# A graph network kernel: the message stage on one in-place ring of eight groups, attention with longer distances between its steps

### Which function is being tuned?

```python
xl = _layer_norm(x, ln_g, ln_b)                      # message stage: norm of every row ...
deg = segment_sum(ones, col); dinv = rsqrt(max(deg, 1))
norm = dinv[row] * dinv[col]                         # ... and its 1/sqrt(degree)
out = segment_sum((xl @ gcn_w)[row] * norm, col) + gcn_b + xl @ rs_w + rs_b
x = LN(x + leaky(batch_norm(out)))                   # x1

h = relu(LN(x @ W1 + b1))                            # embedding
ef = concat([h[row], h[col]])                        # attention
edge_weights = sigmoid(relu(ef @ We1 + be1) @ We2 + be2)
aggr = segment_sum(edge_weights * h[row], col)
gate = sigmoid(concat([h, aggr]) @ Wg + bg)
return LN(x + LN(gate * aggr + (1 - gate) * h))
```

### Which lines change?

In the message stage `x_in` and `y_out` become one buffer `rows` of eight groups, which the applies overwrite in place. A load waits for the store of the group eight before it to have landed, and no longer for the applies; stores are issued six iterations behind the loads instead of three. The applies no longer wait for a store. The small buffers stay four deep (`% KEPT`), and all engines' loops of that stage are unrolled eight wide instead of four. In attention the product `pairs` and its `rectify` move one iteration later, `dot` and `weigh` one, and `sum_rows` two (with `keep` and `differ`); all that follows moves two later, to the store. Buffers stay as they are.

```diff
+    DEEP, KEPT = 8, 4
-        x_in = m.sb("x_in", [P, RING, GROUP, D])
-        y_out = m.sb("y_out", [P, RING, GROUP, D])
+        rows = m.sb("rows", [P, DEEP, GROUP, D])
...
                 def load(s):
-                    if late(s, RING):
-                        sp.wait_ge(act_applied, s.u - RING + 1)
-                        sp.wait_ge(pool_applied, s.u - RING + 1)
-                    sp.dma_start(by_quarter(x_in[:, s.slot]), X[s.u]).then_inc(x_loaded[s.slot], 16)
+                    if late(s, DEEP):
+                        sp.wait_ge(y_stored[s.slot], s.lap * 16)
+                    sp.dma_start(by_quarter(rows[:, s.slot]), X[s.u]).then_inc(x_loaded[s.slot], 16)
 
                 def store(s):
                     sp.wait_ge(act_applied, s.u + 1)
                     sp.wait_ge(pool_applied, s.u + 1)
-                    sp.dma_start(Y[s.u], by_quarter(y_out[:, s.slot])).then_inc(y_stored[s.slot], 16)
-
-                over_units(sp, groups, [(0, load), (3, store)], RING)
+                    sp.dma_start(Y[s.u], by_quarter(rows[:, s.slot])).then_inc(y_stored[s.slot], 16)
+
+                over_units(sp, groups, [(0, load), (6, store)], DEEP)
...
                 def apply(s):
                     act.wait_ge(offset_ready, s.u + 1)
-                    if late(s, RING):
-                        act.wait_ge(y_stored[s.slot], s.lap * 16)
                     for t in range(ON_ACT):
-                        last = act.activation(y_out[:, s.slot, t, :], x_in[:, s.slot, t, :], ACT.Identity, bias=offset[:, s.slot, t:t + 1],
-                                              scale=inverse[:, s.slot, 0, t:t + 1])
+                        last = act.activation(rows[:, s.slot, t, :], rows[:, s.slot, t, :], ACT.Identity, bias=offset[:, s.slot % KEPT, t:t + 1],
+                                              scale=inverse[:, s.slot % KEPT, 0, t:t + 1])
...
-                    over_units(sp, units, [(1, load_rel), (2, load), (4, load_hT), (4, load_keep), (AHEAD + 13, load_x1), (AHEAD + 23, store)], RING)
+                    over_units(sp, units, [(1, load_rel), (2, load), (5, load_hT), (6, load_keep), (AHEAD + 15, load_x1), (AHEAD + 25, store)], RING)
...
-                        (3, dot), (5, gates), (1, turn_edges), (7, turn_n1), (3, sum_rows), (1, pairs)]), RING)
+                        (4, dot), (7, gates), (1, turn_edges), (9, turn_n1), (5, sum_rows), (2, pairs)]), RING)
...
-                        (3, weigh), (5, squash), (1, copy_edges), (14, lambda s: apply1(s, 0)), (7, copy_n1), (14, lambda s: apply1(s, 1)),
-                        (22, lambda s: apply2(s, 0)), (1, rectify), (22, lambda s: apply2(s, 1))]), RING)
+                        (4, weigh), (7, squash), (1, copy_edges), (16, lambda s: apply1(s, 0)), (9, copy_n1), (16, lambda s: apply1(s, 1)),
+                        (24, lambda s: apply2(s, 0)), (2, rectify), (24, lambda s: apply2(s, 1))]), RING)
```

More of the change, by code:

```diff
@@ L650, in make_messages @@
         edges = m.ps("edges", [P, 2, 512])
-        x_loaded, y_stored = m.sems("x_loaded", RING), m.sems("y_stored", RING)
+        x_loaded, y_stored = m.sems("x_loaded", DEEP), m.sems("y_stored", DEEP)
         (ones_ready, hot_ready, edges_counted, degree_ready, measured, totalled, gapped, squared, scaled, widened, packed_ready,
@@ L670, in store @@
                     sp.wait_ge(pool_applied, s.u + 1)
-                    sp.dma_start(Y[s.u], by_quarter(y_out[:, s.slot])).then_inc(y_stored[s.slot], 16)
-                over_units(sp, groups, [(0, load), (3, store)], RING)
+                    sp.dma_start(Y[s.u], by_quarter(rows[:, s.slot])).then_inc(y_stored[s.slot], 16)
+                over_units(sp, groups, [(0, load), (6, store)], DEEP)
                 for slot, q in enumerate(y_stored):
-                    sp.wait_ge(q, len(range(slot, groups, RING)) * 16)
+                    sp.wait_ge(q, len(range(slot, groups, DEEP)) * 16)
             @block.vector
@@ L686, in run @@
                         for t in range(piece * each, (piece + 1) * each):
-                            last = dve.bn_stats(stats[:, s.slot % 2, t, :], x_in[:, s.slot, t, :])
+                            last = dve.bn_stats(stats[:, s.slot % 2, t, :], rows[:, s.slot, t, :])
                         if piece == PIECES - 1:
@@ L692, in total @@
                 def total(s):
-                    b, c = s.slot % 2, s.slot
+                    b, c = s.slot % 2, s.slot % KEPT
                     dve.wait_ge(measured, s.u + 1)
@@ L731, in pack @@
                     dve.wait_ge(widened, s.u + 1)
-                    dve.tensor_tensor(packed[:, b, 0], packed[:, b, 1], totals[:, s.slot, 1], ALU.mult).then_inc(packed_ready, 1)
+                    dve.tensor_tensor(packed[:, b, 0], packed[:, b, 1], totals[:, s.slot % KEPT, 1], ALU.mult).then_inc(packed_ready, 1)
                 def one_hot(s):
@@ L745, in invert @@
                         dve.wait_ge(pool_applied, s.u - 3)
-                    dve.reciprocal(inverse[:, s.slot], of_group(k["roots"], s)).then_inc(inverted, 1)
+                    dve.reciprocal(inverse[:, s.slot % KEPT], of_group(k["roots"], s)).then_inc(inverted, 1)
                 def shift(s):
                     dve.wait_ge(inverted, s.u + 1)
-                    dve.scalar_tensor_tensor(offset[:, s.slot], totals[:, s.slot, 0], -0.5, inverse[:, s.slot, 0],
+                    dve.scalar_tensor_tensor(offset[:, s.slot % KEPT], totals[:, s.slot % KEPT, 0], -0.5, inverse[:, s.slot % KEPT, 0],
                                              ALU.mult, ALU.mult).then_inc(shifted, 1)
-                    dve.tensor_copy(of_group(k["dinv"], s), inverse[:, s.slot, 1])
+                    dve.tensor_copy(of_group(k["dinv"], s), inverse[:, s.slot % KEPT, 1])
                 def lift(s):
                     dve.wait_ge(shifted, s.u + 1)
-                    dve.tensor_tensor(offset[:, s.slot], offset[:, s.slot], inverse[:, s.slot, 1], ALU.add).then_inc(offset_ready, 1)
+                    dve.tensor_tensor(offset[:, s.slot % KEPT], offset[:, s.slot % KEPT], inverse[:, s.slot % KEPT, 1], ALU.add).then_inc(offset_ready, 1)
                 def program(counted, first):
@@ L761, in program @@
                                              (0, measure(1)), (2, lift), (1, widen), (0, measure(2)), (1, pack),
-                                             (0, measure(3))] + first, RING)
+                                             (0, measure(3))] + first, DEEP)
                 dve.memset(ones[:], 1.0).then_inc(ones_ready, 1)
@@ L777, in apply @@
                     act.wait_ge(offset_ready, s.u + 1)
-                    if late(s, RING):
-                        act.wait_ge(y_stored[s.slot], s.lap * 16)
                     for t in range(ON_ACT):
-                        last = act.activation(y_out[:, s.slot, t, :], x_in[:, s.slot, t, :], ACT.Identity, bias=offset[:, s.slot, t:t + 1],
-                                              scale=inverse[:, s.slot, 0, t:t + 1])
+                        last = act.activation(rows[:, s.slot, t, :], rows[:, s.slot, t, :], ACT.Identity, bias=offset[:, s.slot % KEPT, t:t + 1],
+                                              scale=inverse[:, s.slot % KEPT, 0, t:t + 1])
                     last.then_inc(act_applied, 1)
-                over_units(act, groups, [(1, root), (2, apply)], RING)
+                over_units(act, groups, [(1, root), (2, apply)], DEEP)
             @block.gpsimd
@@ L790, in apply @@
                     pool.wait_ge(offset_ready, s.u + 1)
-                    if late(s, RING):
-                        pool.wait_ge(y_stored[s.slot], s.lap * 16)
                     pool.sem_inc(passed, 1)
                     for t in range(ON_ACT, GROUP):
-                        last = pool.tensor_scalar(y_out[:, s.slot, t, :], x_in[:, s.slot, t, :], inverse[:, s.slot, 0, t:t + 1],
-                                                  offset[:, s.slot, t:t + 1], ALU.mult, ALU.add)
+                        last = pool.tensor_scalar(rows[:, s.slot, t, :], rows[:, s.slot, t, :], inverse[:, s.slot % KEPT, 0, t:t + 1],
+                                                  offset[:, s.slot % KEPT, t:t + 1], ALU.mult, ALU.add)
                     last.then_inc(pool_applied, 1)
-                over_units(pool, groups, [(2, apply)], RING)
+                over_units(pool, groups, [(2, apply)], DEEP)
             @block.tensor
@@ L819, in _ @@
                     pe.wait_ge(ones_ready, 1)
-                    over_units(pe, groups, [(0, count)], RING)
+                    over_units(pe, groups, [(0, count)], DEEP)
 def add_messages(nc, k, y, sums, chunks, edge_net=None):
@@ L1883, in _ @@
                     pool.wait_ge(rows_clear, 1)
-                    over_units(pool, units, [(1, gather), (AHEAD + 15, scale)], RING)
+                    over_units(pool, units, [(1, gather), (AHEAD + 17, scale)], RING)
             @block.tensor
@@ L2182, in _ @@
```

(6 more changed lines are left out.)

### What does the profiler show before the change?

The page is one execution under the profiler, slowest core; times in us unless marked ns, Lnnn a source line. Parts: engine busy times, 40 slices in busy tenths (PEclk is TensorE's granted clock), DMA queues, the critical chain, the costliest instruction groups (busy, mean ns, idle before and its releaser), DMA issues. The chain is left out here.

```text
span 3867.5 us, 89198 instructions
## 1 busy us (share of the span) xinstructions
PE 3141.1 (81%) x19833; PEld 2378.0 (61%) x19833; DVE 3208.9 (83%) x10124; ACT 2567.1 (66%) x5605; POOL 2448.0 (63%) x2399
## 2 busy tenths in 40 slices
PE   0011112999999995999999998999999999999993
PEld 0011111666666664888888886777777777777772
DVE  3877774777777777888888883799999999999997
ACT  0025665566665553888888885477887878878777
POOL 2014444777777773787878785566666666667662
PEclk9999999999999996999999998999999999999996
DMA  2037776777777774888888885567777777777773
GB/s 59 4 109 258 261 260 217 216 231 232 233 233 221 216 219 162 300 300 297 298 298 298 297 298 202 181 210 228 233 229 233 234 227 234 227 232 233 228 231 115
DMA packets 492578, 869.36 MB, mean 225 GB/s; under 512 B 71082, under 2 KB 99256, under 8 KB 492364
## 3 DMA queue, kind: packets, MB, share of 16 engines
q1 hardware_dynamic: 452124, 813.78, 64.5%
q0 software_dynamic: 38752, 53.67, 5.7%
q10 hardware_dynamic: 1600, 0.80, 0.1%
HBM read 584.09 MB, written 309.39 MB: 231 GB/s over the span
## 5 line engine op out<-in xcount | busy, mean ns | idle before, releaser
L1870 POOL DMA_INDIRECT att_rows<-h,att_slot_src x588 | 700.9, 1192 | 217.4 <-issue 145.8
L1110 POOL DMA_INDIRECT conv_rows<-messages,conv_slot_src x588 | 616.7, 1049 | 201.6 <-issue 174.3
L1879 POOL TENSOR_TENSOR att_scaled<-att_n1n,k_g_row 128x512 f32<-128x512 f32 x196 | 250.7, 1279 | 290.8 <-ACT att_n1n L1998 277.2
L795 POOL TENSOR_SCALAR msg_y_out<-msg_x_in,msg_inverse,msg_offset 128x128 f32<-128x128 f32 x196 | 162.6, 842 | 374.9 <-DVE msg_offset L757 374.9
L1197 ACT ACTIVATE conv_own_x<-conv_y_in,k_roots 128x128 f32<-128x128 f32 x784 | 250.3, 390 | 184.6 <-DMA conv_y_in<-messages 183.8
L1998 ACT ACTIVATE att_n1n<-att_n,att_small,att_guess 128x128 f32<-128x128 f32 x784 | 339.6, 484 | 2.5 <-DVE att_small L2173 2.5
L2011 ACT ACTIVATE att_out_sb<-att_n,att_small,att_guess 128x128 f32<-128x128 f32 x784 | 338.7, 486 | 1.2 <-DVE att_small L2173 1.1
L811 PE MATMUL msg_edges<-msg_ones,msg_hot 96*128 96x1 bf16 x588 | 46.9, 172 | 325.5 <-DVE msg_hot L738 325.5
L1473 POOL TENSOR_SCALAR emb_x_out<-emb_mixed,emb_small 128x128 f32<-128x128 f32 x392 | 222.3, 575 | 136.1 <-DVE emb_small L1437 136.1
L1482 POOL TENSOR_TENSOR emb_x_biased<-emb_x_out,k_bt_row 128x512 f32<-128x512 f32 x196 | 249.1, 1271 | 72.7 <-DVE emb_x_out L1446 71.3
L1032 DVE TENSOR_TENSOR conv_hot<-c_lane,k_slot_rel 128x384 f32<-128x384 f32 x196 | 109.4, 558 | 205.3 <-PE conv_sum_ps L212 205.3
(11 more groups left out here) (219 smaller groups left out, 10062.9 us busy)
## 6 DMA issues: line engine op xcount, KB each, us to landing
msg_x_in<-in_x SPq DMA_DIRECT2D x49, 1024.0 KB
messages<-msg_y_out SPq DMA_DIRECT2D x49, 1024.0 KB, 5.1
conv_y_in<-messages SPq DMA_DIRECT2D x196, 256.0 KB
conv_scale_in<-scale_rows SPq DMA_DIRECT2D x196, 256.0 KB, 3.7
outT<-conv_o_out SPq DMA_DIRECT2D x196, 256.0 KB, 3.9
emb_x_in<-in_x SPq DMA_DIRECT2D x196, 256.0 KB
emb_o_in<-outT SPq DMA_DIRECT2D x196, 256.0 KB, 2.9
x<-emb_x_biased SPq DMA_DIRECT2D x196, 256.0 KB
```

The lines of the kernel that those rows point to most:

```text
L1110: pool.indirect_dma_start(out=rows[:, s.slot, t, :], out_offset=None, in_=y, in_offset=bass.IndirectOffsetOnAxis(ap=slot_src[:, s.slot, t: ...
L1870: pool.indirect_dma_start(out=rows[:, s.slot, c, :], out_offset=None, in_=h, in_offset=bass.IndirectOffsetOnAxis(ap=slot_src[:, at:at + 1] ...
L1879: pool.tensor_tensor(scaled[:, b], n1n[:, b], k["g2_row"][:].unsqueeze(1).to_broadcast([P, TILES, D]), ALU.mult).then_inc(scaled_ready, 1)
```

### What were the times without the change?

| | before |
|---|---|
| median time | 3853.07 us |
| profiled execution, its own time | 3869.26 us |
| span of the profile | 3867.5 us |
| TensorE / VectorE / ScalarE / GpSimd busy | 81% / 83% / 66% / 63% |
| message stage: first and last start of an apply on ScalarE | 262.9 and 647.1 us |
| message loads and stores | 49 each, 1024.0 KB each |
| message store, issue to landing | 5.1 us, median |
| attention | from about 2,480 us to the end |

### What was expected?

The prediction took the DMA to become the message stage's limit, with TensorE and VectorE nearly always busy in attention. Sum: 3853 - 55 (message stage) + 2 (attention, net) = 3800 us, range 3775 to 3834 us.

### Faster or slower?

Run time went up by 2.2%.

The changed kernel takes 3933.45 us (median of 4 runs, 3931.87 to 3937.45) against 3851.99 us for the kernel before: a ratio of 1.0215, 95% interval 1.0197 to 1.0232, or 81 us more. The profiled execution took 3937.45 us, its span is 3935.7 us.

The account below looks back on a forecast made before the run.

Parts of the forecast that it names:

- The message stage is held back by load and store being issued on one event; parted, it runs into the DMA: Message stage: bursts leave the DMA idle; parting loads from stores makes DMA the limit, 336 us instead of 391, 55 less.
- the DMA's share: Message stage: the DMA engines' busy share rises from 0.79 to 0.92, giving 306 GB/s instead of 263.
- VectorE, said to need 290 us, would not end last against a DMA of 336 us: Message stage: without load waits VectorE needs 74% of the stage, 290 us, so it does not end last.
- More distance in attention can return only TensorE's 0.4% of gaps: Attention: more distance between stages returns only the 0.4% that TensorE idles, some 5 us of 1,300.
- Against it stand only two more iterations to fill and drain, net 2 us lost in attention: Attention: two more fill and drain iterations, about 4 us each in the drain, cost up to 8 us; net 2 lost.
- The way to a slower time was sought in the message stage (loads and stores queueing at 263 GB/s): Message stage gains nothing from mixed loads and stores, attention pays its 8 us and more: 3864 us; slower, chance 0.04.

### Why was the prediction wrong?

The forecast was 3800 us, faster; the kernel took 3933.45 us against 3851.99.

**The main cause.** In attention, GpSimd gathers edge rows into a ring of eight units and may gather unit s only when the sums of unit s-8 are done. The change moved the sums two iterations later, from a lag of 6 to one of 8 (counting the three iterations by which the gathers run ahead of the rest), and left the gather at 1 and the ring at eight. The sums that a gather needs now end one iteration ahead of it instead of three. GpSimd came to wait for them (209.0 us in 700), its three gathers and the multiplication behind them slipped later, and the 1.3 us multiplication no longer ran beside VectorE's batch-norm statistics, which keep their pace, but beside instructions most of which read two buffers in SBUF; one of them stood still until it ended, beside each of 86 multiplications. VectorE was already 99% busy, so its hold-up, 1.45 us a unit instead of 0.54, went straight into the time: a unit (four tiles, 196 in all) took 7.94 us instead of 7.06, 171 us in all. With the gather alone one iteration later the changed kernel took 3766.08 us, 0.9708 of the kernel before; with the multiplication replaced by a memset, which reads nothing, it took 3766.69 us with the wait for the sums still there; and with the old distances, a stricter wait of the gather alone, with no step moved, cost attention 176 us.

**Step by step.**

- *The message stage is held back by load and store being issued on one event; parted, it runs into the DMA.* Right in kind: VectorE's load waits (66.9 us in 260) were gone. Too small in size: a share of 0.92 and 306 GB/s, 55 us less, were forecast; the profile showed 1.03 and 352 GB/s, and the stage ended 98 us earlier. So the term mis-sized here is the DMA's share. That VectorE, said to need 290 us, would not end last against a DMA of 336 us failed with it: from first to last apply the stage took 286.8 us, and VectorE was busy for 99.50 of 100 us.
- *More distance in attention can return only TensorE's 0.4% of gaps.* Too small, too: with the gather moved one iteration later, TensorE had no gap, a unit took 6.98 us instead of 7.06, and attention from first to last dots took 1361.5 us instead of 1377.2, 15.7 us less where 5 were forecast as the most. Where the part beyond TensorE's gaps comes from is not shown.
- *Against it stand only two more iterations to fill and drain, net 2 us lost in attention.* This is the step that failed and turned the sign: attention lost 178 us. The drain grew by 6.5 us, as allowed for. But the distances were taken as slack throughout, while they also use up rings: the one from the gather to the sums spans eight slots, and the change took two of the three iterations left in it. The busy rows of TensorE and VectorE can't show this; the lags of gather and sums against the ring's length do.
- *The way to a slower time was sought in the message stage (loads and stores queueing at 263 GB/s).* That stage did the opposite. No rival looked at GpSimd in attention, whose busy share there was 69%.

**Beside the main cause.** TensorE's granted clock in attention was 0.94 instead of 1.00 after the change. In that stretch TensorE also stood idle for 21.6 of 350 us. The clock was back at 1.00 both with the gather moved and with the memset; how much of the 171 us it adds was not separated. Convolution ran 13 us shorter in the profiled execution after the change than before; over the traces of all eight kernels it took 775 to 825 us with no edit of its own, and why stays open.

**Whether the message ring's gain is seen hung on luck.** With the message ring and the old distances in attention the kernel took 3900.99 us, 1.006 of before, since VectorE's attention loop then lay where its code is loaded again in every lap of eight units; 398 waits that are never executed, put ahead of it, brought 3796.49 us, 0.9742. So the message ring alone is worth 2.6%. In the changed kernel the loop happened to lie well (no instruction packet from 2800 to 3500 us), so this didn't add to its loss.

### What carries over to other kernels?

Before a step is moved later in a software pipeline, list every ring that it frees and count the iterations left: slots, minus the distance from the step that fills to the step that frees; here this fell from three to one, and one was too few. An engine with slack still matters by where its instructions fall in time: keep a GpSimd instruction that reads SBUF beside VectorE instructions that the trace shows at their usual durations (here batch-norm statistics), and pin it there by a wait that is always the last, as ScalarE's apply was before the change. When an edit changes the length of the program ahead of a hot loop, look at the instruction queue's packets in that loop before the edit is judged by its time.

### What did the runs show of the hardware?

- Loads and stores of 1,024 KB each, mixed half and half, moved 352 GB/s at a DMA share of 1.03, against 263 GB/s at 0.79 with both issued on one event.
- A VectorE instruction of 128x32 elements with two SBUF inputs took 1.63 us instead of 0.20 beside a GpSimd multiplication of 1.29 us. Two inputs are not needed: a copy of 128x12 integers was held up too (473 to 1,067 ns on average over the runs with the multiplication in the old place, 154 ns with the memset), and so was a `TENSOR_SCALAR` of 128x32 elements (1.60 to 1.62 us instead of 0.18, six times in the changed kernel). Batch-norm statistics and a subtraction with one input in PSUM kept their durations.
- By where the same attention loop of VectorE lay in its program, its code was loaded again in each lap of eight units or not: 57 packets of 8 KB in 700 us, VectorE idle for 3.3 us at the start of a lap and a lap 5.0 us longer, against none of it with 398 waits put ahead that are never executed.
